# Two layers (attention, then a four-direction selective scan): four states' scan inputs as matrix products with a diagonal, dt*u moved to VectorE, and merged operations in the other stages

## The edit

The letters of WAYS change from two V, two G and twelve S to three p, one d, one G and eleven S. For p and d, GpSimd or VectorE multiplies the identity by B to give four 128x128 diagonals, and TensorE multiplies turned dt*u by them. The spreading of B is gone, dt*u is made by VectorE, and two pairs of ScalarE operations are single ones. In the attention the scores use 64 rows of the array per head, the bias and the maximum are one operation per head, and the gate is three ScalarE operations. In the convolution the projected chunks are split 4 and 5. In the output phase ScalarE normalizes, and its and TensorE's order of work is another.

```diff
+            for h in (0, 2, 1, 3):
+                pair = slice(h // 2 * 2 * HD, (h // 2 + 1) * 2 * HD)
+                ins = nc.tensor.matmul(S_ps[:, h, :], q[pair, t.j, h % 2, q0:q0 + P], k[pair, t.j, k0:k0 + N],
+                                       start=True, stop=True, tile_position=(h // 2 * 2 * HD, 0))
...
-            for h in range(HEADS):
-                rows = slice(h * HD, (h + 1) * HD)
-                ins = nc.scalar.activation(q[rows, t.j, h, :], pr_ps[rows, 0, :], ACT.Copy, scale=SCALE)
+            for odd in range(2):
+                ins = nc.scalar.activation(q[:, t.j, odd, :], pr_ps[:, 0, :], ACT.Copy, scale=scale_of[:, odd:odd + 1])
...
-        def exp_g(t):
-            wait(act, g_made, t.upto(1, 1))
-            wait(act, gated_made, t.upto(1, 1 - J))
-            nc.scalar.activation(gate[:, t.j, :], pr_ps[:, 0, :], ACT.Exp, scale=-1.0).then_inc(g_exp, 1)
+        def make_gate(t, stage):
+
+            here = gate[:, t.j, :]
+            if stage == 0:
+                wait(act, g_copied, t.upto(1, 1))
+                nc.scalar.activation(here, here, ACT.Exp, scale=-1.0).then_inc(gate_step, 1)
+            elif stage == 1:
+                wait(act, gate_step, t.upto(3, 1))
+                nc.scalar.activation(here, here, ACT.Ln, bias=1.0).then_inc(gate_step, 1)
+            else:
+                wait(act, gate_step, t.upto(3, 2))
+                nc.scalar.activation(here, here, ACT.Exp, scale=-1.0).then_inc(gate_step, 1)
 
...
-        def make_gate(t, stage):
-            if stage == 0:
-                wait(dve, g_exp, t.upto(1, 1))
-                nc.vector.tensor_scalar(gate[:, t.j, :], gate[:, t.j, :], 1.0, None, ALU.add).then_inc(gate_step, 1)
-            else:
-                part = slice((stage - 1) * P, stage * P)
-                wait(dve, gate_step, t.upto(1 + T // P, 1))
-                nc.vector.reciprocal(gate[:, t.j, part], gate[:, t.j, part]).then_inc(gate_step, 1)
-
-        def maximum(t, b):
-
+        def copy_g(t):
+            wait(dve, g_made, t.upto(1, 1))
+            wait(dve, gated_made, t.upto(1, 1 - J))
+            nc.vector.tensor_scalar(gate[:, t.j, :], pr_ps[:, 0, :], FLOOR, None, ALU.max).then_inc(g_copied, 1)
+
+        def may_maximum(t, b):
             wait(dve, scored, count(t, b))
             wait(dve, exped, count(t, b - 2))
             wait(dve, lowered, count(t, b - 4))
-            nc.vector.tensor_tensor(S[:, b % 2, :, :], S_ps[:, :, :], bias[:, b % KC, :, :], ALU.add)\
-              .then_inc(biased, 1)
-            wait(dve, biased, count(t, b))
-            nc.vector.tensor_reduce(top[:, b, :], S[:, b % 2, :, :], AX.X, ALU.max).then_inc(topped, 1)
+
+        def maximum(t, b):
+
+            for h in range(HEADS):
+                ins = nc.vector.tensor_tensor_reduce(out=S[:, b % 2, h, :], in0=S_ps[:, h, :], in1=bias[:, b % KC, h, :],
+                                                     scale=1.0, scalar=LOWEST, op0=ALU.add, op1=ALU.max,
+                                                     accum_out=top[:, b, h:h + 1])
+            ins.then_inc(topped, 1)
...
-                        project(*after, range(0, 5) if pair == 0 else range(5, XCHUNKS))
+                        project(*after, range(XBANKS) if pair == 0 else range(XBANKS, XCHUNKS))
...
-    WAYS = "SVSSSGSSSGVSSSSS"
+    WAYS = "SSSpSSpSSGSSpSSd"
     by_scalar = [n for n in range(NS) if WAYS[n] == "S"]
     by_pool = [n for n in range(NS) if WAYS[n] == "G"]
-    by_vector = [n for n in range(NS) if WAYS[n] == "V"]
-    turned_ways = [n for n in range(NS) if WAYS[n] != "V"]
-    PER_S, PER_G, PER_V, PER_T = len(by_scalar), len(by_pool), len(by_vector), len(turned_ways)
+    diag_by_vector = [n for n in range(NS) if WAYS[n] == "d"]
+    diag_by_pool = [n for n in range(NS) if WAYS[n] == "p"]
+    PER_S, PER_G, PER_D, PER_P = len(by_scalar), len(by_pool), len(diag_by_vector), len(diag_by_pool)
...
-        def make_du(tile):
-            wait(pool, dt_made, tile.upto(2, 2))
-            wait(pool, u_loaded[tile.j], tile.turns())
-            wait(pool, du_turned, tile.upto(2, -2))
-            wait(pool, dBu_made, tile.upto(PER_V, -PER_V))
-            nc.gpsimd.tensor_tensor(du[:, tile.j, :, :], dt[:, tile.j, :, :], u[:, tile.j, :, :], ALU.mult)\
-              .then_inc(du_made, 1)
...
+        def make_diag(tile, n):
+            wait(pool, BT_copied, tile.upto(1, 1))
+            wait(pool, b_turned[1], turned_before(tile, diag_by_pool, n, 1))
+            nc.gpsimd.tensor_tensor(diag_p[:, :, :], ident[:, :].unsqueeze(1).to_broadcast([P, CH, P]),
+                                    BT[:, tile.j, :, n:n + 1].to_broadcast([P, CH, P]), ALU.mult).then_inc(diag_p_made, 1)
...
-                if tile.after() and n == 8:
-                    make_du(tile.after())
...
-        def absolute(tile, half):
-            wait(act, dtraw_made, tile.upto(2, half + 1))
-            wait(act, dt_made, tile.upto(2, half - 1))
-            nc.scalar.activation(spl[:, half, :], f_ps[:, half, :], ACT.Abs).then_inc(absed, 1)
+        def absolute(tile):
+            wait(act, dtraw_made, tile.upto(2, 2))
+            wait(act, dt_made, tile.upto(2, 0))
+            nc.scalar.activation(spl[:, :, :], f_ps[:, :, :], ACT.Abs).then_inc(absed, 1)
...
-        def copy_duT(tile, part):
-            wait(act, du_turned, tile.upto(2, part + 1))
-            wait(act, bT_s_made, tile.upto(PER_S, -PER_S))
-            wait(act, bT_g_made, tile.upto(PER_G, -PER_G))
-            nc.scalar.activation(duT[:, tile.j, part * 2:part * 2 + 2, :].rearrange("p c d -> p (c d)"),
-                                 f_ps[:, part, :], ACT.Copy).then_inc(duT_copied, 1)
+        def copy_duT(tile):
+            wait(act, du_turned, tile.upto(2, 2))
+            wait(act, b_turned[1], tile.upto(NS, -NS))
+            nc.scalar.activation(duT[:, tile.j, :, :].rearrange("p (b c) d -> p b (c d)", b=2),
+                                 f_ps[:, :, :], ACT.Copy).then_inc(duT_copied, 1)
...
+        def make_du(tile):
+            wait(dve, dt_made, tile.upto(2, 2))
+            wait(dve, u_loaded[tile.j], tile.turns())
+            wait(dve, du_turned, tile.upto(2, -2))
+            nc.vector.tensor_tensor(du[:, tile.j, :, :], dt[:, tile.j, :, :], u[:, tile.j, :, :], ALU.mult)\
+              .then_inc(du_made, 1)
+
...
-        def make_dBu(tile, n):
-            at = by_vector.index(n)
-            wait(dve, B_spread, tile.upto(PER_V, at + 1))
-            wait(dve, du_made, tile.upto(1, 1))
-            wait(dve, scanned[1], tile.upto(NS, n - 1))
-            nc.vector.tensor_tensor(b_ps[:, n % 2, :, :], du[:, tile.j, :, :],
-                                    B_ps.unsqueeze(1).to_broadcast([P, 2, T]), ALU.mult).then_inc(dBu_made, 1)
+        def make_diag(tile, n):
+            wait(dve, BT_copied, tile.upto(1, 1))
+            wait(dve, b_turned[1], turned_before(tile, diag_by_vector, n, 1))
+            nc.vector.tensor_tensor(diag_d[:, :, :], ident[:, :].unsqueeze(1).to_broadcast([P, CH, P]),
+                                    BT[:, tile.j, :, n:n + 1].to_broadcast([P, CH, P]), ALU.mult).then_inc(diag_d_made, 1)
...
-        front = {7: (lambda t: make_dt(t, 0), lambda t: make_dt(t, 1)), 9: (copy_BT,)}
+        front = {7: (lambda t: make_dt(t, 0), lambda t: make_dt(t, 1)), 8: (make_du,), 9: (copy_BT,)}
...
-                there = ahead(tile, n + 1)
-                if there and there[1] in by_vector:
-                    make_dBu(*there)
+                there = ahead(tile, n + 3)
+                if there and there[1] in diag_by_vector:
+                    make_diag(*there)
...
-        def turn_bT(tile, n):
+        def turn_b(tile, n):
             if WAYS[n] == "S":
                 at = by_scalar.index(n)
                 here = bT_s[:, (tile.j * PER_S + at) % 2, :, :]
                 wait(pe, bT_s_made, tile.upto(PER_S, at + 1))
-            else:
+            elif WAYS[n] == "G":
                 here = bT_g[:, :, :]
                 wait(pe, bT_g_made, tile.upto(PER_G, by_pool.index(n) + 1))
+            elif WAYS[n] == "p":
+                diag = diag_p[:, :, :]
+                wait(pe, diag_p_made, tile.upto(PER_P, diag_by_pool.index(n) + 1))
+            else:
+                diag = diag_d[:, :, :]
+                wait(pe, diag_d_made, tile.upto(PER_D, diag_by_vector.index(n) + 1))
+            wait(pe, duT_copied, tile.upto(1, 1))
             for half in range(2):
                 wait(pe, scanned[half], tile.upto(NS, n - 1))
                 for c in range(CH):
-                    ins = nc.tensor.transpose(b_ps[:, n % 2, half, c * P:(c + 1) * P],
-                                              here[:, c, half * P:(half + 1) * P], ident[:, :])
-                ins.then_inc(bT_turned[half], 1)
-
-        def spread_B(tile, n):
-            at = by_vector.index(n)
-            wait(pe, xd_copied, tile.upto(1, 1))
-            wait(pe, dBu_made, tile.upto(PER_V, at))
-            if at < early_V:
```

(118 more changed lines are left out.)

73 lines of the change are left out of this document (34 added, 39 removed).

## The program it belongs to

```python
# layer 0, x of (256, 256, 128), 4 heads of 32
scores = einsum('bnqhd,bnkhd->bnqkh', q, k) * scale + bias[:, None]
out = einsum('bnqkh,bnkhd->bnqhd', softmax(scores, axis=-2), v)
x = x + out @ Wo * sigmoid(pair_repr @ Wg)
# layer 1, d = 256 channels, N = 16 states, L = 65536 steps, K = 4 directions
def step(h, inp):
    ut, dt, bt, ct = inp
    dA = exp(dt[..., None] * A4)
    h = dA * h + (dt * ut)[..., None] * bt[:, :, None, :]
    return h, einsum('bkdn,bkn->bkd', h, ct)
...
y = (y - mu) * rsqrt(var + LN_EPS) * ln_w + ln_b
x = x + (y * silu(z)) @ W_out.T
```

## Baseline

| what | value |
|---|---|
| time, median of 3 runs | 27759.89 us (27753.64 to 27770.44) |
| the profiled execution | 27770.18 us, span 27768.6 us |
| busy over the span | PE 85%, VectorE 95%, ScalarE 91%, GpSimd 84% |
| attention, 2000 us of it (800 to 2800) | PE 1861.88, DVE 1913.76, ACT 1456.36, POOL 284.82 us busy |
| output, 1168 us that begin in the last scan tiles (26600 to 27768) | PE 852.46, DVE 984.48, ACT 533.09, POOL 625.34 us busy, DMA share 0.62 |
| scan, 17000 to 21000: C product L1242 on POOL, x1470 | 3443.3 us busy, mean 2385 ns |
| the same stretch: scans L1392 on DVE, x2940 | 3497.5 us busy, mean 1259 ns |
| scan, 8000 to 12000: skip product L1507 on PE, 8 per tile, x1440 for 90 tiles | 175.8 us busy |
| attention, 1000 to 2800, DVE: add of the bias L622, maximum L625, reciprocals of the gate L615 | 425.1, 433.2, 334.9 us busy, x355 each |
| attention, 1000 to 2800, PE: scores L464 | 680.7 us busy, x2844 |
| output, 26720 to 27700, DVE: normalization L1658, x476 | 221.2 us busy, mean 526 ns |

### Profiler output for the unedited kernel

How to read it: one execution, slowest core, us unless ns; L and a number is a source line. 1 busy time by engine, 2 the same in 40 slices (tenths; PEclk the granted TensorE clock), 3 DMA queues, 4 the chain that set the end, 5 groups by cost and what they waited for, 6 DMA issues and landing times. The chain is left out here.

```text
span 27768.6 us, 566793 instructions
## 1 busy us (share of the span) xinstructions
PE 23654.1 (85%) x165188; PEld 18815.5 (68%) x165188; DVE 26333.7 (95%) x26859; ACT 25211.4 (91%) x50927; POOL 23223.6 (84%) x10973
## 2 busy tenths in 40 slices
PE   7999887888888888888888888888888888888877
PEld 4666436777777777777777766766666666666665
DVE  6999888999999999999999999999999999999998
ACT  6777448999999999999999999999999999999963
POOL 2111007999999999999999999999999999999974
PEclk8999999999999999999999999999999999999999
DMA  5111343333333333333333333334434333334356
GB/s 166 39 39 40 99 140 116 120 120 119 119 120 120 119 119 121 119 119 119 120 120 119 126 133 134 133 133 133 134 133 134 133 133 134 133 132 133 133 163 196
DMA packets 1633936, 3414.46 MB, mean 123 GB/s; under 512 B 262497, under 2 KB 854881, under 8 KB 1625577
## 3 DMA queue, kind: packets, MB, share of 16 engines
q1 hardware_dynamic: 1542632, 3210.00, 35.2%
q0 software_dynamic: 23552, 168.85, 1.5%
q10 hardware_dynamic: 67584, 33.56, 0.4%
HBM read 2890.26 MB, written 521.67 MB: 123 GB/s over the span
## 5 line engine op out<-in xcount | busy, mean ns | idle before, releaser
L1392 DVE TENSOR_TENSOR_SCAN sc_h<-sc_dA,sc_h,sc_b_ps 128x512 f32<-128x512 f32 x16256 | 19377.1, 1259 | 145.2 <-ACT sc_dA L1314 85.7
L1242 POOL TENSOR_TENSOR sc_hC<-sc_h,sc_Cb 128x1024 f32<-128x1024 f32 x8192 | 19174.5, 2382 | 255.0 <-DVE sc_h L1392 248.8
L1314 ACT ACTIVATE sc_dA<-sc_dt,sc_A 128x512 f32<-128x512 f32 x16384 | 10677.6, 715 | 0.0
L1325 ACT ACTIVATE sc_bT_s<-sc_duT,sc_BT 128x256 f32<-128x256 f32 x24576 | 10446.9, 502 | 225.1 <-PE sc_b_ps L1478 225.1
L1499 PE MATMUL sc_y_ps<-sc_ident,sc_hC 128*128 128x128 f32 x65536 | 8883.4, 282 | 1.5 <-POOL sc_hC L1242 1.2
L1478 PE MATMUL sc_b_ps<-sc_ident,sc_bT_s 128*128 128x128 f32 x49152 | 6766.0, 278 | 2353.3 <-ACT sc_bT_s L1325 1988.6
L1478 PEld LDWEIGHTS sc_b_ps<-sc_ident,sc_bT_s 128*128 128x128 f32 x49152 | 5383.1, 141 | 4283.0 <-issue 2664.4
L1499 PEld LDWEIGHTS sc_y_ps<-sc_ident,sc_hC 128*128 128x128 f32 x65536 | 7833.6, 147 | 2.2 <-POOL sc_hC L1242 1.6
L1250 POOL TENSOR_TENSOR sc_bT_g<-sc_duT,sc_BT 128x1024 f32<-128x1024 f32 x1024 | 1961.8, 1916 | 0.0
L400 POOL TENSOR_TENSOR at_inverse_wide<-at_inverse,at_ones 128x128 f32<-128x128 f32 x512 | 205.5, 401 | 2075.2 <-DVE at_inverse L634 2075.2
L1490 PE MATMUL sc_f_ps<-sc_xd,sc_by_rows 16*128 16x512 f32 x2048 | 1193.7, 663 | 823.0 <-DVE sc_dt L1362 822.2
(11 more groups left out here) (158 smaller groups left out, 20748.6 us busy)
## 6 DMA issues: line engine op xcount, KB each, us to landing
sc_Cb<-C_scratch SPq DMA_DIRECT2D x4096, 512.0 KB, 3.7
sc_u<-u_scratch SPq DMA_DIRECT2D x512, 512.0 KB, 4.2
y_scratch<-sc_yo SPq DMA_DIRECT2D x512, 512.0 KB, 3.3
sc_yp<-y_scratch SPq DMA_DIRECT2D x256, 512.0 KB, 4.2
u_scratch<-cv_us POOLq DMA_DIRECT2D x32, 2048.0 KB, 7.1
u_scratch<-cv_uc POOLq DMA_DIRECT2D x32, 2048.0 KB, 6.6
ou_ya<-y_scratch SPq DMA_DIRECT2D x128, 512.0 KB, 4.5
ou_yb<-y_scratch SPq DMA_DIRECT2D x128, 512.0 KB, 5.5
```

What stands on the lines that cost most here:

```text
L1242: nc.gpsimd.tensor_tensor(hC[:, n % NH, :, :], h[:, n, :, :], Cb[:, piece % NC, n % QS, :].unsqueeze(1).to_broadcast([P, 2, T]), ALU.mult)\
L1314: ins = nc.scalar.activation(dA[:, n % ND, half, :], dt[:, tile.j, half, :], ACT.Exp, scale=A[:, tile.k, half, n:n + 1])
L1325: ins = nc.scalar.activation(bT_s[:, (tile.j * PER_S + at) % 2, c, :], duT[:, tile.j, c, :], ACT.Copy, scale=BT[:, tile.j, c, n:n + 1])
L1392: nc.vector.tensor_tensor_scan(tile.along(h[:, n, half, :]), tile.along(dA[:, n % ND, half, :]), tile.along(b_ps[:, n % 2, half, :]), star ...
```

## Expected

No single engine bounds the scan: ScalarE, GpSimd and VectorE are all 97 to 99% busy. Scan almost nothing, attention -290 us, output -65 us and convolution nothing gave 27,400 us, range 26,750 to 27,950.

## On the chip

New time over old: 0.9878, so faster.

The changed kernel takes 27,424.39 us, median of 4 runs (27,419.5 to 27,430.43), against 27,763.96 us for the kernel before beside it: a ratio of 0.9878, 95% interval 0.9861 to 0.9895. That is 340 us less.

| stage | before, us | after, us | difference |
|---|---|---|---|
| up to the convolution (mostly attention) | 3047.4 | 2708.4 | -339 |
| convolution | 1261.7 | 1055.6 | -206 |
| scan | 22436.6 | 22761.2 | +325 |
| output | 1022.9 | 903.6 | -119 |

A forecast was written before the change was run, and what follows sets the result against it.

The forecast's parts named there:

- Attention: Attention stage: VectorE loses about 6 of 19.3 us per tile, TensorE remains; 18 us per tile, 128 tiles, -290 us.
- Output: Output stage: TensorE at 92% leaves about 0.5 us of 7.9 to gain, -65 us.
- the engines' own work: Scan, per tile: ScalarE 43.3 to 41.6 us, GpSimd 43.4 to 41.9, VectorE 42.6 to 42.1 before waiting.
- the shared port: Scan: two new VectorE operations with two SBUF operands wait behind GpSimd, 0.75 us each; VectorE 43.6 us per tile.
- the step that failed: Scan: products instead of turns for four states take TensorE from 37.0 to 40.3 us per tile, still under the others.

## Afterwards

### Why the prediction was right and where it was wrong

The time, 27,424 us, lies 24 us from the forecast of 27,400. That is luck in good part, for errors of opposite sign met: the scan, forecast to gain almost nothing, lost 325 us, and convolution, attention and output together came out 309 us better than forecast. The direction and the total held; the parts did not.

**Where the gain came from.** The measured 340 us are 664 us gained in the three other stages, less 325 us lost in the scan. With the whole scan of the kernel before put back into the changed kernel it took 27,108 us. Of the gain, 206 us are the convolution, for which the prediction had nothing: it passed over one line that splits nine projection chunks 4 and 5 instead of 5 and 4. With that line put back the kernel took 27,637 us, and VectorE's wait for TensorE's sums rose from 21 to 224 us. The fifth chunk of the old split reuses a PSUM bank, and in that run TensorE stood idle for 157 us until ScalarE had emptied it, so the sums behind it were late too. Such a line has no arithmetic to price; its wait could have been read in the convolution's stretch, where VectorE stood idle for 225 us in front of those sums.

**Attention.** Forecast: VectorE loses about 6 of 19.3 us per tile, TensorE remains, its score products may overlap in pairs, 18 us per tile, 290 us less. Measured 17.6 us per tile (386 blocks in 1700 us, four to a tile) and 339 us less. With the scores back on all 128 rows the kernel took 27,540 us and TensorE was busy for the whole of the stretch from 1000 to 2600 us: the pairing is about 110 us of the gain. In the changed kernel TensorE is busy for 94% of that stretch, VectorE for 72%, which fits the forecast that TensorE is what is left. The size was some 15% short.

**Output.** Forecast 65 us less, measured 119. The forecast took TensorE as 92% busy there and as the limit. The profile before does not show that: TensorE is busy for 852 of 1168 us, 73%, and VectorE for 984, 84%. From 26,720 to 27,700 us TensorE stood idle for 254 us until VectorE had normalized; afterwards, with ScalarE normalizing, it waits 25 us there. Before, then after:

```profile
L1701 PE MATMUL ou_n_ps<-ou_ident,ou_yn 128*128 128x128 f32 x952 | 145.8, 302 | 254.0 <-DVE ou_yn L1658 254.0
```

```profile
L1683 PE MATMUL ou_n_ps<-ou_ident,ou_yn 128*128 128x128 f32 x973 | 133.5, 280 | 25.0 <-ACT ou_yn L1724 25.0
```

In the trace after, VectorE's product of v and z takes 1282 ns in the mean (1695 before) and its addition to the variance 170 ns (984 before). Before, then after:

```profile
L1666 DVE TENSOR_TENSOR ou_vs<-ou_v,ou_sz 128x1024 f32<-128x1024 f32 x119 | 201.7, 1695 | 102.2 <-issue 44.2 <-DVE ou_moments L1643 37.8 <-ACT ou_v L1742 19.5
...
L1652 DVE TENSOR_SCALAR ou_var<-ou_mv 128x4 f32<-128x4 f32 x121 | 119.0, 984 | 4.1
```

```profile
L1648 DVE TENSOR_TENSOR ou_vs<-ou_v,ou_sz 128x1024 f32<-128x1024 f32 x122 | 156.4, 1282 | 361.1 <-issue 284.0 <-ACT ou_v L1732 77.0
...
L1636 DVE TENSOR_SCALAR ou_var<-ou_mv 128x4 f32<-128x4 f32 x122 | 20.8, 170 | 4.2
```

The longest addition to the variance before, four elements per partition, took 2.35 us. Which of these the stage gained from is not shown: no run takes them apart.

**The scan: the engines' own work was summed rightly.** GpSimd was to fall to 41.9 us per tile. When both new VectorE operations read one operand from PSUM and TensorE turned dt*u instead of multiplying it by the diagonals, GpSimd had no idle time and the tile took 42.2 us (each of its three diagonals takes 1.05 us, estimated at 0.96). ScalarE's fall is there (99% to 94% busy).

**The scan: the shared port was foreseen, its form was not.** The two new VectorE operations, dt*u and the diagonal, read two operands from SBUF, and the prediction added 0.75 us of waiting behind GpSimd to each, 1.5 us per tile on VectorE. Measured in the changed kernel: dt*u waited not at all, and GpSimd's product behind it took 0.74 us longer instead; the diagonal showed 1355 ns, 0.69 us of it wait (663 ns with one operand in PSUM). So VectorE waited for half of what was added. With dt*u's second operand read from PSUM (other numbers in u's place) the kernel fell from 27,424 to 27,122 us, and its scan was level with the old one. On VectorE that gain is the diagonal's: it took 749 ns there, 0.61 us less per tile, or 310 us in 512 tiles for the 303 us measured. GpSimd, no longer delayed by dt*u, was nearly done with a product when the diagonal came; this link is read from the timeline of one tile. With the diagonal's operand from PSUM too, the kernel took 27,070 us, so the shared operands cost 354 us in the changed kernel. The Trainium skill, page SBUF — State Buffer, section "SBUF: two separate sides", calls the pair of ports that VectorE and GpSimd share an exclusive lock, held for the whole instruction by whichever starts first; among the VectorE operations that take it are those with two SBUF inputs, against a GpSimd instruction that reads SBUF. The traces agree for one instruction on each side: GpSimd's product took 3.12 us beside dt*u, 2.38 without. They also show a longer wait: with TensorE turning dt*u in place of its four products with diagonals (the factor B left out there), dt*u took 4.9 us in the mean, and in the tile looked at it waited through more than one instruction of GpSimd.

**The scan: the step that failed.** The prediction put TensorE at 40.3 us per tile, "still under the others", and so gave it no wait. The busy time was about right: 9353 us in 229.7 tiles are 40.7 us, and 8789 us in 222.5 are 39.5. But a sum over the tile was compared with a sum. TensorE works in order, and of the four states whose input is now a product with a diagonal, three fall in one half of the tile together with the projections. There it runs nearly without pause, and VectorE waits for the sum of y, 1.53 us per tile against 0.61 before; in the other half TensorE waits for the scans. How much that costs showed only once the port was out of the way: with one operand of both new operations in PSUM the kernel took 27,070 us with the products and 26,263 us with turns in their place, 807 us apart (a turn stands in for a product, without the factor B). With the port shared, the same replacement made it 839 us slower: VectorE hardly waited for TensorE any more, GpSimd had not caught up when dt*u came, and dt*u took 3.7 us longer per tile.

**The main cause.** The kernel got 340 us faster since the convolution's split (206 to 213 us), the attention (339 us) and the output stage (119 us) gained more than the scan lost. The scan lost 325 us although every engine but TensorE had less to do. At GpSimd's 42.2 us per tile it would have taken about 840 us less than the old scan (21,594 against 22,437 us); the two operations with two SBUF operands (354 us) and TensorE's products (807 us beyond turns) together took that and 320 us more back. On VectorE, from 17,000 to 21,000 us, it looks like this: the tile grew from 43.5 to 44.4 us; dt*u and the diagonal, wait included, took 0.10 us more than the two products that they replace (2.56 against 2.46), and VectorE's pauses before scans and for the sum of y grew by 1.2 us, most of it put down to TensorE.

### What to carry to other kernels

When three engines are all 97% busy or more, price each operation that is moved twice: by its own duration, and by what it holds up, for here a product of two SBUF operands on VectorE held up GpSimd (0.74 us) or was held up by it (0.69 us). Compare an in-order engine's load with the others' over stretches between its waits, not over the whole period: 40 of 44 us can still be the limit. And a run that takes one cost away may come out slower because the wait it removed was keeping two others apart; take both away before judging either.

### What the runs showed of the hardware

A VectorE operation with two SBUF operands can wait through more than one GpSimd instruction. With turns in place of products dt*u, 1.2 us of work, took 4.9 us in the mean of 87; one of them waited through the rest of a product, a second product and a diagonal. With turns and dt*u's operand in PSUM a diagonal of 0.66 us took 3.7 us in the mean of 88. In the changed kernel the same diagonal waited only 0.7 us, beside a GpSimd that was also busy; what decides between the two was not found.

TensorE's granted clock fell after a pause. With the products replaced by turns, TensorE stood idle for 5.13 us behind the held dt*u; the windows of that run, in the columns of those above, show that pause, what came after it, and a stretch 8 us later:

```profile
18006.00:18011.50 5.50, 0.60 (x6) 0.36 (x4) 5.50 (x2) 5.38 (x12) 3.40 (x3) 0.99 0.51 191
18011.80:18016.50 4.70, 4.64 (x21) 4.25 (x22) 4.70 (x6) 2.94 (x6) 3.48 (x2) 0.50 0.02 6
18020.00:18024.00 4.00, 4.00 (x39) 4.00 (x38) 4.00 (x4) 4.00 (x8) 3.79 (x3) 1.00 0.34 131
```

The granted clock is 0.99, then 0.50, the lower of its two levels (1.2 of 2.4 GHz), then 1.00. The eight turns of a state that took 1.04 to 1.09 us at the upper level took 1.91 to 2.29 us at the lower. Over the scan the granted clock was 0.96 to 0.97 before the change and 1.00 after, with TensorE busier.
